# Six slots instead of four for the context tiles of a decoder kernel, with its context loop written out

**Trace summary.** One profiled execution on the slowest core, in us unless ns is written; L12 is line 12 of the kernel. 1 busy time (PEld: TensorE's weight loads), 2 busy tenths in 40 slices (PEclk: granted clock), 3 DMA queues, 4 the chain that ended last, 5 costly groups with the idle time before them and its releaser, 6 DMA issues.

```text
span 3938.4 us, 49004 instructions
## 1 busy us (share of the span) xinstructions
PE 2843.6 (72%) x14884; PEld 1891.5 (48%) x14884; DVE 1987.5 (50%) x4001; ACT 1202.2 (31%) x1925; POOL 1156.6 (29%) x812
## 2 busy tenths in 40 slices
PE   0577777777777776777767777677776777777776
PEld 0345544554445544455444555445553555445544
DVE  6535464363633637345363454635455354643637
ACT  1215222161222612225122342214322152221611
POOL 2242223412233122331233322342223422234222
PEclk9989888898798987889878998889888799888987
DMA  6336104550045500564014630327204371045500
GB/s 182 35 81 152 26 6 54 100 140 11 4 63 100 134 6 12 70 109 109 6 18 73 127 81 6 30 73 144 53 6 42 78 153 27 6 54 104 137 11 6
DMA packets 503879, 258.94 MB, mean 66 GB/s; under 512 B 213167, under 2 KB 501703, under 8 KB 502599
## 3 DMA queue, kind: packets, MB, share of 16 engines
q1 hardware_dynamic: 436982, 221.53, 29.3%
q10 hardware_dynamic: 66560, 33.56, 3.7%
HBM read 129.67 MB, written 125.35 MB: 65 GB/s over the span
## 4 chain that ended last, share of the span: by engine, by line
PE 47%; DVE 24%; issue 9%; ACT 7%; POOL 4%; DMA 4%; DVEq 1%; ACTq 1%; SPq 0%; POOLq 0%
PE PS L1282 41%; PE PS L1285 6%; DMA arena<-in_ctx 4%; DVE ss L1072 3%; DVE arena L1081 3%; DVE arena L421 2%; ACT arena L871 2%; ACT arena L878 2%; DVE arena L426 2%; DVE arena L418 2%; POOL rn L366 1%; POOL arena L438 1%; POOL rstd L366 1%; DVE bnst L1024 1%; DVE arena L1035 1%
## 5 line engine op out<-in xcount | busy, mean ns | idle before, releaser
L1285 PE MATMUL PS<-ident,arena 128*128 128x128 f32 (+1 forms) x3356 | 580.1, 302 | 707.3 <-POOL arena L438 286.7
L1282 PE MATMUL PS<-arena 128*17 128x128 f32 (+5 forms) x6656 | 853.5, 337 | 138.2 <-DVE arena L1081 69.4
L1285 PEld LDWEIGHTS PS<-ident,arena 128*128 128x128 f32 (+1 forms) x3356 | 408.8, 153 | 926.7 <-POOL arena L438 310.5
L1282 PEld LDWEIGHTS PS<-arena 128*17 128x17 f32 (+2 forms) x6656 | 585.8, 137 | 303.6 <-DVE arena L1081 95.6
L366 POOL TENSOR_TENSOR rn<-rn,mhalf 128x16 f32<-128x16 f32 (+1 forms) x136 | 413.5, 3040 | 405.2 <-DVE rn L1222 210.3
L366 POOL TENSOR_TENSOR rstd<-rstd,mhalf 128x1 f32<-128x1 f32 (+3 forms) x153 | 104.2, 681 | 1166.1 <-DVE rstd L1029 650.7
L1282 PE MATMUL PS<-cwk,arena 128*128 128x512 f32 (+1 forms) x832 | 376.3, 595 | 22.9 <-ACT arena L810 20.3
L1124 DVE CUSTOM_DVE_ANT_0 PS<-PS,arena 128x512 f32<-128x512 f32 x512 | 343.1, 711 | 96.5 <-PE PS L1282 96.5
L871 ACT ACTIVATE arena<-PS,nmax 128x512 f32<-128x512 f32 x512 | 351.9, 690 | 75.2 <-DVE nmax L1124 65.6
L725 POOL TENSOR_TENSOR arena<-arena,mass_mask 128x512 f32<-128x512 f32 x128 | 163.4, 1277 | 571.8 <-ACT arena L871 571.8
L1024 DVE BATCH_NORM_STATS2 bnst<-arena 128x6 f32<-128x256 f32 (+1 forms) x104 | 44.2, 425 | 546.8 <-DMA arena<-in_ctx 545.8
(11 more groups left out here) (163 smaller groups left out, 3842.9 us busy)
## 6 DMA issues: line engine op xcount, KB each, us to landing
arena<-bias_scr SPq DMA_DIRECT2D x128, 336.0 KB, 3.3
prob_scr<-arena SPq DMA_DIRECT2D x128, 336.0 KB, 3.8
bias_scr<-M ACTq DMA_DIRECT2D x64, 512.0 KB, 4.3
q_scr<-arena SPq DMA_DIRECT2D x128, 128.0 KB
arena<-k_scr SPq DMA_DIRECT2D x64, 256.0 KB, 10.6
arena<-q_scr SPq DMA_DIRECT2D x128, 128.0 KB, 3.1
arena<-in_ctx SPq DMA_DIRECT2D x96, 128.0 KB, 2.1
arena<-far_scr SPq DMA_DIRECT2D x64, 182.0 KB, 18.6
```

The source lines that it names most:

```text
L1282: return pe.matmul(o, l, r, start=start, stop=stop, **kw)
L1285: return pe.transpose(o, i, ident[0:i.shape[0], 0:i.shape[0]])
```

**Old kernel.**

| what | value |
|---|---|
| time, median of 3 runs | 3943.86 us (3927.78 to 3953.85) |
| the profiled execution: its time, its span | 3940.16 us, 3938.4 us |
| mean granted clock of TensorE | 0.879 of full speed |
| PE (TensorE matmul) busy | 2843.6 us, 72% |
| DVE (VectorE) busy | 1987.5 us, 50% |
| ACT (ScalarE) busy | 1202.2 us, 31% |
| POOL (GpSimd) busy | 1156.6 us, 29% |
| chain that ended last, by engine | PE 47%, DVE 24%, issue 9%, ACT 7%, POOL 4%, DMA 4% |

**Task.**

```python
x = x + attn(layernorm(x), ...)                     # 16 heads of 16, relative positions
x = x + xattn(layernorm(x), ctx, ...)               # the change lies here
x = x + ffn_fp4(x, w_gate, w_up, w_down)

def xattn(Q, C, ...):
    Qn, Kn, Vn = layernorm(Q)*g + b, layernorm(C)*g + b, layernorm(C)*g + b
    q, k, v = heads(Qn @ wq), heads(Kn @ wk), heads(Vn @ wv)     # 16 heads of 64
    qn, kn = q / |q|, k / |k|
    out = (qn @ kn.T) @ v                           # no softmax
    x = Q + out @ wo + bo
    return x + gelu(layernorm(x) @ w1 + b1) @ w2 + b2
```

**Modification.**

`Kn` gets six slots in place of four; its added 512 columns lie ahead of the old ones, in space that was free at that time. A tile's slot is now i % 6, and its load waits for the Gram product of tile i-6 in place of i-4; the first six loads are issued together where the first four were. The other rings (four slots of scaled keys, two of the rest) stay as they were. VectorE and TensorE walked tiles 0 to 7 in a loop of two turns of four and tiles 8 to 12 written out; now all 13 are written out, as they already were on the other engines. The helper `ctx_tiles` goes.

```diff
+CSLOTS = 6
-        Kn = carve(1024, (4, E), only_attn + 1536)
+        Kn = carve(CSLOTS * E, (CSLOTS, E), only_attn + 1024)
...
-                def load_ctx(i, q):
-                    n = crows(i)
-                    sp.wait_ge(cg_done, cdone(b, i - 4) + 1)
+                def load_ctx(i):
+                    n, q = crows(i), i % CSLOTS
+                    sp.wait_ge(cg_done, cdone(b, max(i - CSLOTS, -1)) + 1)
...
-                for q in range(4):
-                    load_ctx(q, q)
+                for i in range(CSLOTS):
+                    load_ctx(i)
...
-                    if exists(i + 4):
-                        load_ctx(i + 4, q)
+                    if exists(i + CSLOTS):
+                        load_ctx(i + CSLOTS)
...
-                    per = (CT + 3 - q) // 4
-                    dve.wait_ge(ctx_loaded[q], 16 * per * b + 4 * (i - q) + 17)
+                    per = (CT + CSLOTS - 1 - q) // CSLOTS
+                    dve.wait_ge(ctx_loaded[q], 16 * (per * b + i // CSLOTS + 1) + 1)
...
-                    x = Kn[0:n, q, :]
+                    x = Kn[0:n, i % CSLOTS, :]
...
-                ctx_tiles(dve, ctx_dve)
+                ctx_unrolled(ctx_dve)
...
-                ctx_tiles(pe, ctx_pe)
+                ctx_unrolled(ctx_pe)
```

More of the change, by code:

```diff
@@ L251, in build @@
         bias_stored = sem("bias_stored")
-        ctx_loaded = [sem(f"ctx_loaded{q}") for q in range(4)]
+        ctx_loaded = [sem(f"ctx_loaded{q}") for q in range(CSLOTS)]
         cz_ready = sem("cz_ready", 5)
@@ L457, in ctx_unrolled @@
                 body(i, i % 4)
-        def ctx_tiles(eng, body):
-            with eng.Fori(0, CMAIN // 4) as it:
-                for q in range(4):
[L464 to L468, removed]
         EDGES_AT = 2
@@ L1018, in norm_stats @@
                 def norm_stats(i, q):
-                    n, p = crows(i), q % 2
+                    n, p, q = crows(i), q % 2, i % CSLOTS
                     st = Steps(dve_norm, "dve_norm", b * CT + i)
-                    per = (CT + 3 - q) // 4
-                    dve.wait_ge(ctx_loaded[q], 16 * per * b + 4 * (i - q) + 17)
+                    per = (CT + CSLOTS - 1 - q) // CSLOTS
+                    dve.wait_ge(ctx_loaded[q], 16 * (per * b + i // CSLOTS + 1) + 1)
                     st(dve.bn_stats(bnst[0:n, p, :], Kn[0:n, q, :]))
@@ L1349, in t_ctx @@
                     for c in range(2):
-                        ins = tr(bank(6 + p, c * 128, c * 128 + n), Kn[0:n, q, c * 128:(c + 1) * 128])
+                        ins = tr(bank(6 + p, c * 128, c * 128 + n), Kn[0:n, i % CSLOTS, c * 128:(c + 1) * 128])
                     ins.then_inc(ct_psum, cinc(i))
@@ L1365, in g_ctx @@
                     for m in range(NM):
-                        ins = mm(bank(m // 2, (m % 2) * E, (m % 2 + 1) * E), kns[0:n, q, m * 128:(m + 1) * 128], Kn[0:n, q, :],
+                        ins = mm(bank(m // 2, (m % 2) * E, (m % 2 + 1) * E), kns[0:n, q, m * 128:(m + 1) * 128], Kn[0:n, i % CSLOTS, :],
                                  False, True, skip_group_check=True)
```

**Forecast.** The prediction took the load waits to bound the context loop before, and TensorE after. Nine steps x (12.3 - 8.1) gave 302 us in eight batches, less 2 us per batch: 3943.9 - 286 = 3658 us, range 3600 to 3740.

**Effect.** Faster: a run takes 6.7% less time than it did.

The changed kernel takes 3676.49 us (median of 4 runs, 3670.19 to 3676.7) against 3935.82 us for the kernel before beside it: a ratio of 0.9332, 95% interval 0.9293 to 0.937, that is 6.7% faster. The profiled execution has a span of 3668.3 us, 270.1 us less than before.

The account below looks back on a forecast made before the run.

Parts of the forecast that it names:

- the load leaves the chain: Context loop: with six slots a load has about 16 us of lead against 2 us of loading, so no step waits.
- TensorE then bounds a step: Context loop: TensorE is the busiest engine, 7.62 us a step at full clock, ahead of GpSimd's 5.40; step 8.1 us.
- hand-overs: Context loop: 0.5 us added to TensorE's 7.62 us for passing work between engines, giving 8.1 us a step.
- the clock would be full: Context loop: with hardly a pause TensorE runs at full clock, Gram matmuls 3.74 us against 6.69 at half (estimate).
- The slower rival, half clock throughout: Context loop: TensorE stays at half clock, 13.9 us a step, 115 us more, 4060 us; slower by over 1%: 0.02.
- the earlier key loads cost 2 us per batch by crowding the edge stores: Context loop: key loads start earlier and crowd the edge stores, taking back 2 us of the gain per batch.
- writing the loop out is about zero: Context loop: writing it out removes one turn per batch and adds code, an effect of about zero.
- The sum: Whole kernel: nine steps save 38 us per batch, 302 us in eight; less 2 per batch, 286 us saved.

**Why the prediction was right, and which of its terms were off.**

The main cause: with four slots a tile's load waited for the Gram product of the tile four before it, and stood on the path of every step from the fifth tile on, with VectorE's in-order work behind it. Six slots took 72 waits and 545.8 us of VectorE's idle time away, a step fell from 12.3 us on average to 7.11 us, and the time fell from 3935.82 to 3676.49 us, ratio 0.9332. With the loop written out but four slots kept, the 72 waits stay (551.2 us) and the ratio is 0.9965, so the gain is the slots'.

Point by point:

- **That the load leaves the chain.** Right: the statistics after wait for no load at all, though a load lands no sooner than before (median 2.5 us against 2.1). Even one slot more is enough for the step: with five slots VectorE still waits for loads, 0.9 us at a time, but a step takes 7.11 us too.
- **That TensorE then bounds a step.** Right: in the step from 1082.72 to 1089.82 it is busy 7.10 of 7.10 us, GpSimd 5.35. The size was off: the forecast took 7.62 us of work and 0.5 us for hand-overs, 8.1 us, and measured were 7.11 us and no pause. The 7.62 us came from a step with pauses, in which its two transposes counted 0.44 us and its other matmuls 7.18 us; in the chain after they count 0.22 and 6.89 us, all at a granted clock of 1.00. Nine steps per batch were so over-priced by 9 x 1.0 = 9 us.
- **That the clock would be full.** Right in the steps: the granted clock is 1.00 from 1061.13 to 1111.00 us, where TensorE never pauses, the higher of its two levels, 2.4 GHz. The slower rival, half clock throughout, did not come. But the loop as a whole had 0.93: in the pause at the edge store, 1125.18 to 1135.86 us, the granted clock was 0.63, and the 24 matmuls behind it took 10.03 us in place of 6.89. With the edge stores two steps earlier, and no such pause, the whole loop had 1.00. Before, the loop had 0.86; in a step of 13.5 us with 2.9 us of pause the granted clock was 0.75, a mean of both levels, and a Gram product took 6.69 us where it takes 3.74 at the full clock. The pause alone does not explain this: a step of 10.7 us with 3.1 us of pause, earlier in the same batch, had 1.00. Per batch TensorE's busy time fell by 17.7 us for the same matmuls and its idle time by 16.4 us. Of the 17.7 us, nine times 0.5 us is the difference of 7.62 and 7.11 us that shows at the full clock as well, so some 13 of the 34.0 us saved are the clock's (estimate) and the rest is pauses. The Trainium skill ("TensorE: Matmul & The Clock Gate", Part 1: The HAM clock gate) says that the clock has two levels and that recent activity of the engine chooses between them; the trace agrees in kind, with 1.00 in all gapless steps and 0.75 to 0.86 in the steps with pauses from 1155 to 1246 us of the trace before.
- **That the earlier key loads cost 2 us per batch by crowding the edge stores.** The mechanism was right, the size far off. An edge store issued at 1112.20 us landed 19.07 us later, and GpSimd stood 112.7 us in all before its edge products, 14.1 per batch. With the edge products and stores begun two steps earlier that wait is 0.5 us, the loop takes 84.59 us in place of 98.25, and the time is 3577.25 us, ratio 0.9031: the crowding costs 13.7 us of the loop per batch, not 2 (over the whole kernel the profiled spans differ by 94.3 us, the ratios by 3.0%). Some 10.2 us of it are idle time of TensorE and 3.4 us slower matmuls, after the clock fell. With the key loads held back until the last edge store had landed, every edge store of the batch landed in 4.4 to 5.1 us, so the key loads are the cause; but then TensorE waited 14.7 us per batch for the queries, and the ratio was 0.9337. The stores were slow beside the key loads before the change as well, 19.3 and 14.3 us for the last two of the third batch, but no engine waited for them. What the forecast gave no reason for is its 2 us, and what it missed is who waits: now GpSimd must wait for such a store, and the root that VectorE needs for the last tile stands behind it in GpSimd's order, so a late store stops three engines.
- **That writing the loop out is about zero.** Nearly: with it alone, and four slots, the time fell by 0.35% (0.1 to 0.6%).
- **The sum.** Forecast were 286 us, 36 per batch; measured are 270.1 us between the spans and 34.0 us in the loop of a batch. Per batch the steps were priced too high by 9 us and the crowding too low by 12 us, which nearly cancel; that the sum came out so near is partly luck.

The Trainium skill ("DMA: Bandwidth & Descriptors", Queues, rings and completion order) says that each DMA engine takes turns between the queues that have work for it. That fits an edge store from ScalarE's queue that slows down beside key loads from SyncE's; from 1112.0 to 1131.3 us the packets of SyncE's queue took 93.4% and those of ScalarE's queue 23.8% of the 16 engines' time, 117% together, but the turns themselves are not shown.

**What to carry to other kernels.**

A load that waits for the tile whose slot it takes belongs to the cycle of the loop. Where a wait for it ends an in-order engine's idle time in each step, one more slot can take that whole wait out of the cycle: here a step fell from 12.3 to 7.11 us, far more than the 2 us of the load, and part of it was TensorE's clock. Before you add slots, look at what stands behind the loads in the issuing engine's order: those transfers start earlier as well. What it cost to meet them was set here by who waits for the transfer that is slowed: no engine did before the change, and it cost 14 us per batch once GpSimd needed an edge store's buffer again. Moving the stores that are waited for ahead of the crowd gave that back; holding the crowd back only moved the wait.

**What was not expected of the hardware.**

A store of 512 KB whose median landing is 4.8 us took 19.07 us beside the key loads, although the bytes moved hardly differ: 121 GB/s in the step in which it was issued and 174 GB/s around the pause, against 165 GB/s in an undisturbed step. The DMA share, however, is 1.16 and 1.17 against 0.56: here the same or less traffic in bytes filled the engines' time, so the share is what shows the crowd, not the GB/s. Why the key loads fill the engines at so few bytes, and which of them (the two kinds of key loads, or the query loads behind them) slows the store, no run takes apart.
